# Scatter tables, first loads and one square root: a reordering in a fused graph-network kernel

## The chip, the cores and the metric

The kernel runs on one core of a Trainium2 chip. A core has five instruction queues that run at the same time and meet only through semaphores: TensorE (PE in the profile; it reads its weights in a step of its own, PEld), VectorE (DVE), ScalarE (ACT), GpSimd (POOL) and SyncE (SP, which here issues transfers only). Transfers are carried by 16 DMA engines. The metric is the time of one execution on the device in microseconds, the median of several runs.

## The reference

100,000 nodes have 128 features each; 25,000 edges have 64 features, a source and a destination node, and are sorted by destination.

```python
def ref(x, src, dst, edge_attr, W1, b1, W2, b2, U1, c1, U2, c2):
    h   = maximum(layernorm(x), 0)                         # no scale, no shift
    m   = relu(concat([h[src], edge_attr], 1) @ W1 + b1) @ W2 + b2
    agg = segment_sum(m, dst, num_segments=100000)
    u   = relu(concat([h, agg], 1) @ U1 + c1) @ U2 + c2
    return x + u
```

All is float32.

## The kernel before

The work goes in 49 groups. A group holds 2,048 nodes as 16 rows of tiles, `xin[r]` (128 partitions x 16 x 128), and 512 edges as 4 tiles. Every node is first computed as if no edge pointed to it (for these, agg is 0): normalised, transposed in four quarters (`bT`), multiplied by `U1a` (`bP`), evicted by ScalarE with a ReLU (`uT`, four evictions `evac_u`), multiplied by `U2` into `bO`, added to `xin` by VectorE (`add_out`) and stored to `out`. The edges of a group gather the source and the destination rows of `x` (`xs`, `xd`; four indirect transfers of 128 rows each), go through the message network, and a scan along the sorted edges (`run`, line 875) sums the messages of one destination. The last edge of each destination holds the finished sum; its row is computed in `bE`, added to `xd` (`v_oute`), and written over the node's row of `out` by four indirect transfers, the scatter. Edges that are not the last one of their destination get an index out of range and are dropped.

Each engine has its order written out by hand, and nothing else sets it. GpSimd does the gathers and scatters: in round g it gathers group g + 2 and then scatters group g − 1, and the first 16 gathers (line 403) use a small table made from the first 1,024 indices. A scatter has three conditions: the table `row_idx` (tested once, in round 1), the group's edge rows, and the landed store of the group's node rows, which the scatter must not be overtaken by:

```python
if g == 1:
    pool.wait_ge(s_idx, 2)
    pool.wait_ge(s_late_flag, 1)
    late = pool.value_load(flags[0:1, 1:2])
if g > 0:
    pool.wait_ge(v_oute, g)
    pool.wait_ge(s_store[(g - 1) % R], 16 * ((g - 1) // R + 1))
    scatter(g - 1, row_idx)
```

VectorE takes the statistics of the next group's rows (line 687), makes variance and reciprocal square root of the group after (`ln_...`; ScalarE gives the root, line 588), normalises 9 of the 16 node rows (line 757), and does the additions, bias seeds and the scan. ScalarE normalises the other 7 node rows (line 559) and all edge rows (line 572) and empties the PSUM banks. The scatter tables `out_idx` and `row_idx` need the rows `wf` and the count of late edges `bad_sum` (`end_rows`, VectorE in group 0), a transpose on TensorE in group 1, and two copies with a flag (`scatter_tables`, VectorE in group 1). SyncE issues the loads of the node tiles (`load_x`), edge features, the mask of the scan, and the stores. The very first node load goes out on ScalarE's queue. All setup (weights, products of weights, index tables) stands ahead of group 0 on each engine.

Of the kernel before, what the change touches and what calls it, by code (L numbers as in the profile page):

```python
# [6 lines left out]
def bass_preln_gnn(  # L7
# [33 lines left out]
    ACT = mybir.ActivationFunctionType  # L41
# [6 lines left out]
    T = 16  # L48
# [31 lines left out]
    with ctx:  # L80
# [179 lines left out]
        def _(sp):  # L260
            def load_x(base, s):
                sp.dma_start(xin[s][:, :, :], node_rows(x, base)).then_inc(s_x[s], 16)
# [17 lines left out]
            load_keys(dst)  # L280
            load_src(src)
# [46 lines left out]
            load_x(GN, 1)  # L328
            load_attr(GE, 1)
            load_x(2 * GN, 2)  # L330

            sp.wait_ge(s_mrow, 1)
            sp.dma_start(mask_dram, mrow[:, :]).then_inc(s_mstore, 16)
            sp.wait_ge(s_mstore, 16)
            load_mask(0, 0)
            load_mask(1, 1)

# [214 lines left out]
        def _(act):  # L552
# [24 lines left out]
            act.dma_start(xin[0][:, :, :], node_rows(x, 0)).then_inc(s_x[0], 16)  # L577
# [21 lines left out]
            for n in range(2):  # L599
                act.wait_ge(s_ends_ps, n + 1)  # L600
                nc.scalar.activation(in_idx[:, :, n, :].rearrange("p g c -> p c g"),
                                     bO[n][:, 0:C * G].rearrange("p (c g) -> p c g", c=C), ACT.Copy).then_inc(s_in_idx, 1)
            root(0, slice(0, T + C))
# [15 lines left out]
            def group(i, k):  # L619
# [25 lines left out]
                if g > 0:  # L645
                    act.wait_ge(v_out, Q * g)
                    nc.scalar.activation(quad_of(bO[1]), c2_quad, ACT.Copy).then_inc(a_seed, 1)
                if more:
                    root(g + 2)
                norm_tiles(s, k % R, range(T - 1, T))  # L650
                evac_u(g, 2)
# [20 lines left out]
        def _(dve):  # L672
# [113 lines left out]
            V_.tensor_tensor(out=mrow[:, :], in0=d_cur, in1=d_prev, op=ALU.is_equal).then_inc(s_mrow, 1)  # L786
# [31 lines left out]
            def end_rows():  # L818

                V_.tensor_tensor(out=same_next, in0=d_cur, in1=d_next, op=ALU.is_equal).then_inc(s_idc, 1)  # L820
                V_.tensor_scalar(bound[:, :], gidx[:, :], float(GN), float(GN), ALU.mult, ALU.add).then_inc(s_idc, 1)
                V_.tensor_scalar(lastg[:, :], gidx[:, :], float(LAST), float(FAR), ALU.is_equal, ALU.mult).then_inc(s_idc, 1)
                dve.wait_ge(s_idc, 4)
                V_.tensor_scalar(bound[:, :], bound[:, :], float(NODE_LAST), lastg[:, 0:1], ALU.min, ALU.add).then_inc(s_idc, 1)
                dve.wait_ge(s_ends, 2)
                V_.scalar_tensor_tensor(out=wf, in0=same_next, scalar=float(FAR), in1=df,
                                        op0=ALU.mult, op1=ALU.add).then_inc(s_idf, 1)
                dve.wait_ge(s_idc, 5)
                V_.tensor_scalar(bad, df, bound[:, 0:1], None, ALU.is_ge).then_inc(s_idc, 1)
                dve.wait_ge(s_idc, 6)  # L830
                V_.reduce_sum(bad_sum[:, 1:2], bad, axis=AX.X).then_inc(s_bad, 1)

            def scatter_tables():
                dve.wait_ge(s_idx_ps, 1)
                V_.tensor_copy(out_idx[:, :, :].rearrange("p g c -> p c g"),
                               bE[:, 0:C * G].rearrange("p (c g) -> p c g", c=C)).then_inc(s_idx, 1)
                dve.wait_ge(s_late_ps, 1)
                V_.tensor_copy(flags[0:1, 1:2], late_ps[0:1, :]).then_inc(s_late_flag, 1)
                V_.tensor_scalar(skip[:, :], late_ps, 1.0, float(FAR), ALU.min, ALU.mult).then_inc(s_skip, 1)
                dve.wait_ge(s_skip, 1)  # L840
                V_.tensor_scalar(row_idx[:, :, :].rearrange("p g c -> p c g"),
                                 bE[:, 0:C * G].rearrange("p (c g) -> p c g", c=C), skip[:, 0:1], None, ALU.add).then_inc(s_idx, 1)
# [9 lines left out]
            def group(i, k):  # L852
# [13 lines left out]
                if more:  # L866
# [9 lines left out]
                                      ALU.mult, ALU.add).then_inc(v_run, 1)  # L876
                if more:
                    ln_inverse(g + 2)
# [14 lines left out]
                if g == 0:  # L893
                    end_rows()
                if g == 1:
                    scatter_tables()
# [19 lines left out]
        def _(pe):  # L916
# [61 lines left out]
            def group(i, k):  # L978
# [42 lines left out]
                if g == 1:  # L1021
                    pe.wait_ge(v_oute, 1)
                    pe.wait_ge(s_idf, 1)
                    index_columns(wf, bE).then_inc(s_idx_ps, 1)
                    pe.wait_ge(s_bad, 2)
                    mm(late_ps, ones[0:G, :], bad_sum[:, 1:2], start=True, stop=True).then_inc(s_late_ps, 1)
# [12 lines left out]
                def update_edges():  # L1039
                    wait(pe, v_oute, g)  # L1040
                    if g == 0:
                        pe.wait_ge(s_starts, 1)
                    if g == 1:
                        pe.wait_ge(s_idx, 2)
                        pe.wait_ge(s_late_flag, 1)
                    bias(bE, g)
                    pe.wait_ge(a_ue, g + 1)
                    output(bE, ueT, False).then_inc(p_oute, 1)
# [35 lines left out]
```

## Time and profile before

| what | value |
|---|---|
| median of 3 runs | 802.09 us (801.16 to 802.75) |
| profiled execution | 805.23 us, span of its instructions 803.4 us |
| busy share of the span | TensorE 93%, VectorE 91%, ScalarE 83%, GpSimd 72% |
| GpSimd | 599 instructions, nearly all of them indirect transfers |
| mean DMA rate | 207 GB/s |
| mean granted clock of TensorE | 0.988 of full |

The time of an execution is somewhat longer than the span, which runs from the first to the last instruction on the core. The busy shares are averages: they tell how full an engine is, not which of them sets the end. For that one looks at waits and at the chain of work that ended last.

### The profile page before, as it was taken

How to read it: one execution, taken by the hardware profiler on the slowest of the kernel's cores; microseconds unless marked ns; L12 is line 12 of the kernel's file. 1: busy time of each engine (PE TensorE's matmuls, PEld its weight loads, DVE VectorE, ACT ScalarE, POOL GpSimd, SP SyncE). 2: the span in 40 equal slices, each digit the busy share in tenths (PEclk: the TensorE clock that was granted, in tenths of full speed). 3: DMA queues.
4: the chain of work that ended last, by engine and by line, in shares of the span. 5: the costliest groups of instructions: out<-in, count | busy, mean ns of one | idle time of the engine just before them, and what ended most of it. 6: DMA issues, size and time to landing. Idle time of an engine off the chain costs nothing.

```text
span 803.4 us, 15333 instructions
## 1 busy us (share of the span) xinstructions
PE 745.4 (93%) x4193; PEld 548.1 (68%) x4242; DVE 733.7 (91%) x2687; ACT 665.3 (83%) x1480; POOL 574.6 (72%) x599
## 2 busy tenths in 40 slices
PE   1789999999999999999999999999999989999982
PEld 1467777777767767777766766777777667777662
DVE  4899999999989989999999999999999989999861
ACT  2678989989888978998988888898889879898871
POOL 5726777777777777777777777777777777777732
PEclk9999999999999999999999999999999999999997
DMA  7344666665666656666567666657657665766421
GB/s 233 122 164 163 228 207 213 240 228 193 235 236 196 220 205 232 193 246 235 190 235 242 196 218 225 228 193 251 226 191 247 234 195 212 247 217 204 173 98 57
DMA packets 75262, 166.01 MB, mean 207 GB/s; under 512 B 39404, under 2 KB 46852, under 8 KB 62764
## 3 DMA queue, kind: packets, MB, share of 16 engines
q1 hardware_dynamic: 54780, 127.48, 44.8%
q0 software_dynamic: 18816, 36.12, 15.3%
q10 hardware_dynamic: 1584, 1.44, 0.7%
q8 instruction: 35, 0.57, 0.3%
q14 instruction: 47, 0.39, 0.1%
HBM read 90.59 MB, written 76.86 MB: 208 GB/s over the span
## 4 chain that ended last, share of the span: by engine, by line
POOL 56%; issue 30%; PE 6%; DVE 3%; DMA 3%; POOLq 0%; ACT 0%; SPq 0%; DVEq 0%
POOL out_dram L504 21%; POOL xs L499 18%; POOL xd L499 16%; PE bO L962 2%; PE bP L949 1%; PE bT L940 1%; POOL xs L403 1%; DMA xd<-in_x_dram,first_idx 1%; DMA xd<-in_x_dram,in_idx 1%; POOL xd L403 1%; DMA run<-in_dst_dram 1%; DVE xin L850 0%; DVE y L757 0%; POOLq L504 0%; DVE st L687 0%
## 5 line engine op out<-in xcount | busy, mean ns | idle before, releaser
L504 POOL DMA_INDIRECT out_dram<-xd,row_idx x192 | 191.1, 995 | 86.2 <-issue 74.0
L499 POOL DMA_INDIRECT xs<-in_x_dram,in_idx x188 | 183.1, 974 | 57.3 <-issue 56.4
L499 POOL DMA_INDIRECT xd<-in_x_dram,in_idx x188 | 179.9, 957 | 58.9 <-issue 56.1
L962 PEld LDWEIGHTS bO<-U,uT 128*128 128x128 f32 x1568 | 196.1, 193 | 27.9 <-issue 27.4
L962 PE MATMUL bO<-U,uT 128*128 128x128 f32 x1568 | 210.7, 278 | 0.9
L949 PE MATMUL bP<-hT,U1a 128*128 128x512 f32 x392 | 206.4, 608 | 0.9
L559 ACT ACTIVATE y<-xin,shift,rstd 128x128 f32<-128x128 f32 x344 | 158.9, 491 | 0.0
L687 DVE BATCH_NORM_STATS2 st<-xin 128x6 f32<-128x128 f32 x784 | 155.8, 274 | 0.0
L616 ACT ACTIVATE uT<-bP,c 128x512 f32<-128x512 f32 x196 | 133.4, 681 | 23.3 <-PE bP L949 23.3
L940 PE MATMUL bT<-ident,y 128*128 128x128 f32 x784 | 121.3, 278 | 27.5 <-ACT y L559 16.5
L850 DVE TENSOR_TENSOR xin<-bO,xin 128x512 f32<-128x512 f32 x196 | 133.0, 679 | 9.3 <-PE bO L962 9.3
L757 DVE TENSOR_SCALAR y<-xin,mean,rstd 128x128 f32<-128x128 f32 x440 | 129.2, 356 | 5.9 <-DVE rstd L737 0.9
L940 PEld LDWEIGHTS bT<-ident,y 128*128 128x128 f32 x784 | 90.9, 142 | 60.3 <-ACT y L559 37.8
L554 ACT ACTIVATE hT<-bT 128x512 f32<-128x512 f32 x196 | 115.2, 588 | 7.8 <-PE bT L940 7.8
L572 ACT ACTIVATE ys<-xs,shift,rstd 128x128 f32<-128x128 f32 x196 | 80.8, 482 | 31.4 <-DVE shift L748 31.4
L949 PEld LDWEIGHTS bP<-hT,U1a 128*128 128x128 f32 x392 | 67.6, 193 | 53.7 <-issue 53.1
L754 DVE COPY bO<-c 128x512 f32<-128x512 f32 x146 | 101.1, 692 | 1.7
L572 ACT ACTIVATE yd<-xd,shift,rstd 128x128 f32<-128x128 f32 x196 | 85.5, 490 | 0.0
L687 DVE BATCH_NORM_STATS2 st<-xs 128x6 f32<-128x128 f32 x196 | 42.1, 276 | 25.1 <-DMA xd<-in_x_dram,in_idx 18.9
L875 DVE TENSOR_TENSOR_SCAN run<-mask,run,bM 128x512 f32<-128x512 bf16 x49 | 62.2, 1269 | 0.5 <-PE bM L1018 0.5
L962 PEld LDWEIGHTS bE<-U,ueT 128*128 128x128 f32 x392 | 51.5, 191 | 1.8
L1016 PE MATMUL bM<-zT,V 128*128 128x512 f32 x98 | 50.0, 592 | 2.6
(109 smaller groups left out, 886.0 us busy)
## 6 DMA issues: line engine op xcount, KB each, us to landing
xin<-in_x_dram SPq DMA_DIRECT2D x48, 1024.0 KB
out_dram<-xin SPq DMA_DIRECT2D x48, 1024.0 KB, 4.2
erow_dram<-xd SPq DMA_DIRECT2D x48, 256.0 KB
ea<-in_edge_attr_dram SPq DMA_DIRECT2D x49, 128.0 KB, 3.1
mask<-mask_dram SPq DMA_DIRECT2D x49, 128.0 KB, 3.3
out_dram<-xd,row_idx POOLq DMA_INDIRECT x192
xs<-in_x_dram,in_idx POOLq DMA_INDIRECT x188
xd<-in_x_dram,in_idx POOLq DMA_INDIRECT x188
```

The costliest lines, as they stand in the source:

```text
L499: pool.indirect_dma_start(t[:, c, :], None, x, bass.IndirectOffsetOnAxis(in_idx[:, g, n, c:c + 1], 0)).then_inc(s_src[g % R], 16)
L504: pool.indirect_dma_start(out, bass.IndirectOffsetOnAxis(table[:, g, c:c + 1], 0), xd[g % R][:, c, :], None, bounds_check=NODES - 1, oob_i ...
L554: return nc.scalar.activation(o, i, ACT.Relu, scale=SQD)
L559: last = nc.scalar.activation(y[s][:, j, :], xin[r][:, j, :], ACT.Identity, scale=rstd[s][:, j:j + 1], bias=shift[s][:, j:j + 1])
L572: last = nc.scalar.activation(tile[s][:, k, :], t[:, k, :], ACT.Identity, scale=rstd[s][:, T + j:T + j + 1], bias=shift[s][:, T + j:T + j ...
L616: nc.scalar.activation(uT[k][:, :, :].rearrange("d c p -> d (c p)"), bP[0][:, :], ACT.Relu, bias=c1[:, 0:1]).then_inc(a_u, 1)
L687: last = nc.vector.bn_stats(st[:, j, :], t[:, k, :])
L757: return V_.tensor_scalar(y[s][:, k, :], xin[r][:, k, :], mean[s][:, k:k + 1], rstd[s][:, k:k + 1], ALU.subtract, ALU.mult)
L850: V_.tensor_tensor(out=o, in0=bO[q % 2][:, :], in1=o, op=ALU.add).then_inc(v_out, 1)
L940: last = nc.tensor.transpose(bank[:, k * P:(k + 1) * P], t, ident[:, :])
L949: mm(bP[0][:, :], U1a[:, :], h[:, :], start=True, stop=True).then_inc(p_pre, 1)
L962: last = mm(bank[:, c * D:(c + 1) * D], u[:, c, :], U2[:, :], start=False, stop=c == 3, skip_group_check=seeded)
```

## The change

Three things move. (1) The scatter tables are made in group 0: VectorE makes `wf` and `bad_sum` at the end of its setup, and needs one column for the count; TensorE transposes in group 0, behind its third update; VectorE makes the flag and the skip value behind the scan of group 0; ScalarE does the two big copies into `out_idx` and `row_idx`. The mask row `mrow` also goes to ScalarE, as 1 − `first`. (2) The first node load moves from the head of ScalarE's queue to SyncE's, behind the index rows and the keys; the second waits until the first four source gathers have landed and stands behind the edge features and the mask's store, the third waits for the first destination gathers. (3) In every group ScalarE's square root moves behind the last of its node rows and the third eviction.

```diff
@@ SyncE
             load_keys(dst)
+            load_x(0, 0)
             load_src(src)
...
             load_attr(0, 0)
-            load_x(GN, 1)
             load_attr(GE, 1)
-            load_x(2 * GN, 2)
-
             sp.wait_ge(s_mrow, 1)
             sp.dma_start(mask_dram, mrow[:, :]).then_inc(s_mstore, 16)
+            sp.wait_ge(s_xs0, C * 16)
+            load_x(GN, 1)
             sp.wait_ge(s_mstore, 16)
             load_mask(0, 0)
             load_mask(1, 1)
+            sp.wait_ge(s_src[0], landed(0))
+            load_x(2 * GN, 2)
@@ ScalarE
-            act.dma_start(xin[0][:, :, :], node_rows(x, 0)).then_inc(s_x[0], 16)
...
+            act.wait_ge(s_firsts, 1)
+            nc.scalar.activation(mrow[:, :], first, ACT.Copy, scale=-1.0, bias=1.0).then_inc(s_mrow, 1)
             root(0, slice(0, T + C))
...
-                if more:
-                    root(g + 2)
                 norm_tiles(s, k % R, range(T - 1, T))
                 evac_u(g, 2)
+                if more:
+                    root(g + 2)
+                if g == 0:
+                    act.wait_ge(s_idx_ps, 1)
+                    act.wait_ge(s_skip, 1)
+                    act.wait_ge(s_late_flag, 1)
+                    nc.scalar.activation(out_idx[:, :, :].rearrange("p g c -> p c g"),
+                                         bE[:, 0:C * G].rearrange("p (c g) -> p c g", c=C), ACT.Copy).then_inc(s_idx, 1)
+                    nc.scalar.activation(row_idx[:, :, :].rearrange("p g c -> p c g"),
+                                         bE[:, 0:C * G].rearrange("p (c g) -> p c g", c=C), ACT.Identity,
+                                         bias=skip[:, 0:1]).then_inc(s_idx, 1)
                 act.wait_ge(p_hT, Q * g + 4)
@@ VectorE
-            V_.tensor_tensor(out=mrow[:, :], in0=d_cur, in1=d_prev, op=ALU.is_equal).then_inc(s_mrow, 1)
...
-            def end_rows():
-
-                V_.tensor_tensor(out=same_next, in0=d_cur, in1=d_next, op=ALU.is_equal).then_inc(s_idc, 1)
...
-                V_.tensor_scalar(bad, df, bound[:, 0:1], None, ALU.is_ge).then_inc(s_idc, 1)
-                dve.wait_ge(s_idc, 6)
-                V_.reduce_sum(bad_sum[:, 1:2], bad, axis=AX.X).then_inc(s_bad, 1)
-
-            def scatter_tables():
...
+            V_.tensor_tensor(out=same_next, in0=d_cur, in1=d_next, op=ALU.is_equal).then_inc(s_idc, 1)
...
+            V_.tensor_scalar(bad_sum[:, 1:2], d_cur[:, GE - 1:GE], bound[:, 0:1], None, ALU.is_ge).then_inc(s_bad, 1)
+
+            def late_rows():
+
                 dve.wait_ge(s_late_ps, 1)
+                V_.tensor_scalar(skip[:, :], late_ps, 1.0, float(FAR), ALU.min, ALU.mult).then_inc(s_skip, 1)
                 V_.tensor_copy(flags[0:1, 1:2], late_ps[0:1, :]).then_inc(s_late_flag, 1)
...
                                       ALU.mult, ALU.add).then_inc(v_run, 1)
+                if g == 0:
+                    late_rows()
...
-                if g == 0:
-                    end_rows()
-                if g == 1:
-                    scatter_tables()
@@ TensorE
                 update(g, 2, hT[0])
-                if g == 1:
-                    pe.wait_ge(v_oute, 1)
+                if g == 0:
+                    pe.wait_ge(s_starts, 1)
                     pe.wait_ge(s_idf, 1)
                     index_columns(wf, bE).then_inc(s_idx_ps, 1)
```

## Rows read from the trace of the kernel before

**Rows 1.** The chain that ended last, whole span: its shares by engine.

```profile
POOL 56%; issue 30%; PE 6%; DVE 3%; DMA 3%; POOLq 0%; ACT 0%; SPq 0%; DVEq 0%
```

**Rows 2.** Timeline, GpSimd: start us, us, instruction, [idle before it, and what ended it].

```profile
7.46 1.23 POOL L403 DMA_INDIRECT xs<-in_x_dram,first_idx  x1 [5.47 <-DVE first_idx L680]
...
26.55 0.94 POOL L403 DMA_INDIRECT xd<-in_x_dram,first_idx  x1 [0.30 <-issue]
...
46.71 0.94 POOL L499 DMA_INDIRECT xd<-in_x_dram,in_idx  x1 [0.30 <-issue]
63.83 1.02 POOL L504 DMA_INDIRECT out_dram<-xd,row_idx  x1 [16.18 <-issue]
```

**Rows 3.** Tile row_idx, who waited for it: us in all, times.

```profile
  POOL out_dram L504: 16.2, 1
```

**Rows 4.** Windows, one stretch: busy us (x instructions) by engine, PEclk, DMA share, GB/s.

```profile
63.80:756.90 693.10, 678.70 (x3854) 500.28 (x3898) 664.88 (x2439) 607.53 (x1356) 526.96 (x540) 1.00 0.64 218
```

**Rows 5.** Timeline, VectorE, the scans of two neighbouring groups.

```profile
147.99 1.27 DVE L875 TENSOR_TENSOR_SCAN run<-mask,run,bM 128x512 f32<-128x512 bf16 x1
...
162.89 1.27 DVE L875 TENSOR_TENSOR_SCAN run<-mask,run,bM 128x512 f32<-128x512 bf16 x1
```

**Rows 6.** Timeline, VectorE, from the start into group 1.

```profile
8.80 3.17 DVE L687 BATCH_NORM_STATS2 st<-xin 128x6 f32<-128x128 f32 x16
...
17.93 0.88 DVE L687 BATCH_NORM_STATS2 st<-xs 128x6 f32<-128x128 f32 x4 [5.37 <-DMA xs<-in_x_dram,first_idx]
...
24.06 0.83 DVE L687 BATCH_NORM_STATS2 st<-xd 128x6 f32<-128x128 f32 x4
...
34.23 0.87 DVE L687 BATCH_NORM_STATS2 st<-xs 128x6 f32<-128x128 f32 x4 [0.76 <-DMA xd<-in_x_dram,first_idx]
...
42.30 0.67 DVE L820 TENSOR_TENSOR flat<-flat 49x512 f32<-49x512 int32 x1
...
44.98 1.48 DVE L757 TENSOR_SCALAR y<-xin,mean,rstd 128x128 f32<-128x128 f32 x5
...
61.39 0.50 DVE L835 CAST out_idx<-bE 128x196 int32<-128x196 f32 x1
...
62.39 1.34 DVE L757 TENSOR_SCALAR y<-xin,mean,rstd 128x128 f32<-128x128 f32 x5
```

**Rows 7.** Timeline, SyncE's queue: the issue of transfers.

```profile
3.33 0.32 SPq L273 DMA_DIRECT2D ueT<-in_src_dram  x1
...
48.16 0.35 SPq L358 DMA_DIRECT2D out_dram<-xin  x1
...
52.02 0.34 SPq L262 DMA_DIRECT2D xin<-in_x_dram  x1
...
65.57 0.35 SPq L358 DMA_DIRECT2D out_dram<-xin  x1
```

**Rows 8.** The chain that ended last in order of time, its first and last stretch.

```profile
1.34 4.33 DMA run<-in_dst_dram
...
788.02 2.05 DMA out_dram<-xin
...
790.93 0.34 POOL out_dram L504
```

**Rows 9.** Line 403, the first gathers: time to landing.

```profile
DMA to landing us min/median/max: 2.6/4.6/6.3
```

**Rows 10.** Windows of 1 us, TensorE alone: busy us, PEclk, DMA share, GB/s.

```profile
47.00:48.00 1.00, 1.00 (x5) 0.50 0.23 66
```

**Rows 11.** Timeline, TensorE, group 0.

```profile
37.81 0.66 PE L940 MATMUL bT<-ident,y 128*128 128x128 f32 x4 [3.18 <-ACT y L559]
```

**Rows 12.** Timeline, ScalarE, a free-running group and the tail.

```profile
149.37 0.59 ACT L554 ACTIVATE hT<-bT 128x512 f32<-128x512 f32 x1
...
765.74 0.22 ACT L588 ACTIVATE st_root<-st_v 128x24 f32<-128x24 f32 x1 [3.83 <-DVE st_v L718]
```

**Rows 13.** Line 875, the scan: duration ns min/median/max, first and last start.

```profile
L875 DVE TENSOR_TENSOR_SCAN run<-mask,run,bM x49: 1256/1270/1280, 37.6 to 782.0; 128x512 f32<-128x512 bf16 x49
```

More of the change, by code:

```diff
@@ L647, in group @@
                     nc.scalar.activation(quad_of(bO[1]), c2_quad, ACT.Copy).then_inc(a_seed, 1)
+                norm_tiles(s, k % R, range(T - 1, T))
+                evac_u(g, 2)
                 if more:
                     root(g + 2)
-                norm_tiles(s, k % R, range(T - 1, T))
-                evac_u(g, 2)
+                if g == 0:
[7 more added lines that the diff above has]
+                                         bias=skip[:, 0:1]).then_inc(s_idx, 1)
                 act.wait_ge(p_hT, Q * g + 4)
@@ L816, in _ @@
             V_.tensor_copy(bias_parts[64:65, :], c2_rest2[64:65, :]).then_inc(s_c2, 1)
-            def end_rows():
-                V_.tensor_tensor(out=same_next, in0=d_cur, in1=d_next, op=ALU.is_equal).then_inc(s_idc, 1)
[L821 to L828, printed above, removed]
-                V_.tensor_scalar(bad, df, bound[:, 0:1], None, ALU.is_ge).then_inc(s_idc, 1)
-                dve.wait_ge(s_idc, 6)
-                V_.reduce_sum(bad_sum[:, 1:2], bad, axis=AX.X).then_inc(s_bad, 1)
@@ L833, in scatter_tables @@
-            def scatter_tables():
-                dve.wait_ge(s_idx_ps, 1)
-                V_.tensor_copy(out_idx[:, :, :].rearrange("p g c -> p c g"),
-                               bE[:, 0:C * G].rearrange("p (c g) -> p c g", c=C)).then_inc(s_idx, 1)
+            V_.tensor_tensor(out=same_next, in0=d_cur, in1=d_next, op=ALU.is_equal).then_inc(s_idc, 1)
+            V_.tensor_scalar(bound[:, :], gidx[:, :], float(GN), float(GN), ALU.mult, ALU.add).then_inc(s_idc, 1)
+            V_.tensor_scalar(lastg[:, :], gidx[:, :], float(LAST), float(FAR), ALU.is_equal, ALU.mult).then_inc(s_idc, 1)
@@ new lines, in _ @@
+            dve.wait_ge(s_idc, 4)
+            V_.tensor_scalar(bound[:, :], bound[:, :], float(NODE_LAST), lastg[:, 0:1], ALU.min, ALU.add).then_inc(s_idc, 1)
+            dve.wait_ge(s_ends, 2)
+            V_.scalar_tensor_tensor(out=wf, in0=same_next, scalar=float(FAR), in1=df,
+                                    op0=ALU.mult, op1=ALU.add).then_inc(s_idf, 1)
+            dve.wait_ge(s_idc, 5)
+            V_.tensor_scalar(bad_sum[:, 1:2], d_cur[:, GE - 1:GE], bound[:, 0:1], None, ALU.is_ge).then_inc(s_bad, 1)
@@ L837, in scatter_tables @@
+            def late_rows():
                 dve.wait_ge(s_late_ps, 1)
+                V_.tensor_scalar(skip[:, :], late_ps, 1.0, float(FAR), ALU.min, ALU.mult).then_inc(s_skip, 1)
                 V_.tensor_copy(flags[0:1, 1:2], late_ps[0:1, :]).then_inc(s_late_flag, 1)
[L839 to L842, printed above, removed]
@@ L1041, in update_edges @@
                     if g == 0:
-                        pe.wait_ge(s_starts, 1)
-                    if g == 1:
                         pe.wait_ge(s_idx, 2)
```

## The prediction

> **What bounds the kernel now.** I read the chain that ended last first. It gives GpSimd 56% of the span and "issue" 30% [rows 1]: for most of the time the end hangs on one gather or scatter following another on GpSimd's queue. Then I asked whether that queue ever stops. In its timeline 0.30 us stand between any two instructions, with one exception: the last gather that has no condition starts at 46.71 and takes 0.94, and the next instruction, the first scatter, starts at 63.83, after 16.18 us [rows 2]. The view of the tile `row_idx` names what it waited for: the scatter table [rows 3]. From there to 756.9 us GpSimd ran 540 instructions in 693.1 us [rows 4], 1.2835 us each, 15.40 us for the twelve of a group, so no pause of weight is left in them. The compute engines are quicker: where nothing is late, the scans of two neighbouring groups on VectorE stand 14.90 us apart [rows 5]. The group rate from 63.8 us on is therefore GpSimd's, and the end is its resume time, 45 such rounds, and a tail of two groups. What resumes GpSimd earlier moves the end one for one, until compute, at 14.90 against 15.40, is the later one.
>
> **The change, part by part.**
>
> *Scatter tables.* They are made from 61.39 to 62.39 in group 1 [rows 6], and that holds GpSimd until 63.83. Made in group 0 they are ready near 40 us and no longer last. What is late next, the code says: the scatter of group 0 also waits for that group's edge rows and for the landed store of its output. The store is issued at 48.16, and the load queued behind its landing starts at 52.02 [rows 7], so it lands within 3.9 us. From such a landing to the scatter that it frees, the end of the chain shows 0.86 us (788.02 + 2.05 to 790.93) [rows 8]. With nothing else moved the scatter would start near 52.0 + 0.9 = 52.9: a gain of 10.9.
>
> *First loads.* The 1 MB load of the first node tile no longer goes ahead of the two small index loads. The second of these lands 4.33 us after its issue at 1.34 [rows 8]. How quickly it lands alone no row shows; bounds are the 2.6 us of the quickest gather [rows 9] and no gain. I take 3.0, so it lands at 4.3 and the first gather starts at 6.1 instead of 7.46. Gathers follow at (26.55 − 7.46)/15 = 1.27 us [rows 2], the fourth starts at 9.9. In the old order it landed at 17.93, 6.6 us after its start, and VectorE idled 5.37 us for it [rows 6], with the second and third node loads just ahead of it on the DMA engines. These now wait for that very landing. Gathers land after 2.6/4.6/6.3 us (least, median, most) [rows 9]; I take 4.2, so 14.1. The first node load itself stands behind the keys in SyncE's queue now, near 3.3 where the source load was [rows 7]; with the 3.9 us of an equal store it lands near 7.2. VectorE began on that tile at 8.80, for 3.17 us [rows 6]; even 2 us late its statistics are covered by the gather until 14.1.
>
> VectorE then needs 24.06 − 17.93 = 6.1 us [rows 6], less about 0.6 for the mask row that goes to ScalarE, to come to the destination rows: 19.6. The last gather of these, the eighth, starts at 15.0, beside the second node load, which 14.1 releases. The case of a gather beside such a load is the one that starts at 26.55 [rows 2] and holds VectorE until 34.23 [rows 6], 7.7 us. The median would give 19.6, that one 22.7. I take 5.6, so 20.6 instead of 24.06: 3.5 earlier.
> The Trainium skill ("DMA: Bandwidth & Descriptors", Queues, rings and completion order) says that each DMA engine takes turns between the queues that have work, packet by packet. By that rule the new order only moves the collision from the source gathers to the destination gathers; the 7.7 us agree, and with them in full the sum below would be 2.1 smaller.
>
> *Group 0.* From the destination rows to the store's issue it takes 48.16 − 24.06 = 24.1 now. Out go the 2.7 us of `end_rows` (42.30 to 44.98) and the 0.76 us of waiting at 34.23 [rows 6], since its gather has the head start. In come some 1.7 us of the same rows in the setup (the last two 512-wide passes, about 1 us by the 0.67 of the pass at 42.30, shrink to one column) and 0.2 for the flag and the skip value behind the scan: 22.5. On ScalarE the two table copies, 0.5 us each as VectorE's of that shape at 61.39, stand behind the scan and hold up the third transposed quarter, the edge activations and the fourth eviction by 0.6 to 1.5 us. VectorE comes to its last addition 2.5 us sooner, and both come out together: I cost the copies at nothing, and at 1.0 if that cover is gone. So the store goes out at 20.6 + 22.5 = 43.1, lands at 47.0, and the first scatter starts at 47.9. GpSimd, from 6.1 on, is through with its 32 gathers at 46.3; its long wait shrinks to about 1.6 us. That is 15.9 earlier.
>
> *Group 1.* Its store followed after 65.57 − 48.16 = 17.4 [rows 7]; without the 1.0 us of tables 16.4. The second scatter can start at 43.1 + 16.4 + 3.9 + 0.9 = 64.3, against 47.9 + 15.4 = 63.3 by GpSimd's own pace: 1.0 lost, 14.9 left. From group 2 on compute's period is the shorter, and no store is late again. One more term: TensorE was granted half its clock, the 1.2 GHz level, from 47 to 48 us [rows 10], after a pause for late rows. In the new group 0 it pauses some 4 us while ScalarE waits for the scan and copies; such a spell would lengthen the way to the store by about 1.5. After the 3.18 us pause that ended at 37.81 [rows 11] matmuls ran at full length, so I charge a quarter: 0.4.
>
> *The square root.* In a free-running group ScalarE is through its third eviction at 149.37 [rows 12], and the scan, behind which the reciprocal needs the root, ends at 147.99 + 1.27 = 149.26 [rows 5]. Behind the eviction the 0.22 us root [rows 12] ends at 149.6: VectorE waits 0.4 us in each group. TensorE has some room to run ahead and gives back about half. The compute period becomes 15.1, at most 15.3, still under 15.40, and I cost it at nothing; if GpSimd were no cover, 48 times 0.2 to 0.4 would be 10 to 20 us. Where a gather is late it helps: in the last but one group ScalarE stood 3.83 us in front of the root [rows 12], with a row and an eviction behind it that were ready. That counts once, in the tail. VectorE's chain there stays as it is, so between 0 and 3.8 I take 0.4.
>
> **Sum.** 14.9 − 0.4 + 0.4 = 14.9 us. The profiled execution took 805.23 (span 803.4); one like it should take 790.3. The median of the runs is 802.09, 3.1 lower, so 787.2; I say 787.
>
> **Rivals.**
> 1. *The start is late all the same*: destination gathers 7.7 us, half clock in full, the copies uncovered. With 2.1 + 1.1 + 1.0 off, the gain is 10.7, with index loads no quicker 9.3: 791 to 793. For it speaks that GpSimd is done by 48 in any case, so that all rests on group 0's store.
> 2. *Compute becomes the bound.* The first scan stood at 37.6 and the last at 782.0 [rows 13]. The first comes at 20.6 + (37.6 − 24.1) − 0.8 + 1.7 = 35.0, the second about 17 later, then 47 periods: at 15.1 the last is at 762, with GpSimd as the bound at 782 − 15 = 767. At 15.3 compute is later, at 771, and the gain is 11; at 15.45 it is 4. Against it: only part of the root's wait should come through. 791 to 798.
> 3. *Slower.* The same mechanism with its price in full: the root behind the eviction delays the reciprocal by 0.42 and the next transposed quarter, behind it on ScalarE, by 0.22, and the two come on top of each other in every group. From a period of (782 − 52)/47 = 15.53 on, 0.63 above 14.90, the change loses; the two prices just reach that point, and at 15.6 the time is 805.
> 4. *No change*: the resume moves and the end doesn't, as periods near 15.5 eat it: within 0.2% of 802.
>
> **How the numbers follow.** The forecast (784.5 to 790) has 0.70, rivals 1 and 2 have 0.11 each, rivals 3 and 4 0.04 each. About 0.2% is what a measurement of this kernel can tell from no change. Faster: 0.70 + 0.11 + 0.11 = 0.92; same 0.04; slower 0.04. The low end adds the quickest bounds (index loads 0.4, source and destination gathers 1.0 each, no late store in group 1 1.0): 18.3 or 783.8; I go to 783.5. The high end takes in rival 1 and the first half of rival 2: 794.
>
> **What would show it.** The first gather near 6 instead of 7.46; the first source statistics near 14; GpSimd's longest wait 1 to 4 us, ended by the landing of the first output store and not by `row_idx`; the first scatter near 48, the second near 64; from there again 1.28 us for each GpSimd instruction, and VectorE now and then still waiting for a late gather (if it never does, compute is the bound, and rival 2 or 3 holds). Scans of free-running groups 15.0 to 15.3 apart, with a short wait ahead of each reciprocal. The prediction is wrong if the first scatter comes after 51, or if scatters wait for output stores beyond group 2.

## The result and the profile after

| | before | after |
|---|---|---|
| median | 802.42 us (4 runs, 801.16 to 803.00) | 796.65 us (4 runs, 795.59 to 797.75) |
| profiled execution (span) | 805.23 (803.4) us | 797.75 (796.0) us |

The ratio is 0.9928, with a 95% interval of 0.9911 to 0.9945: faster by 0.7%, 5.8 us, where 15 us were forecast. Line numbers in the new kernel are a little higher: the root is line 589, the scan 877, the scatter 506, the reciprocal 736.

The chain that ended last, shares by engine, answers to [rows 1]:

```profile
PE 84%; ACT 9%; DVE 2%; issue 2%; DMA 1%; POOL 0%; ACTq 0%; POOLq 0%; DVEq 0%
```

GpSimd had 56% of it and now has next to none; TensorE has it nearly all. The waits say the same from the other side (us in all, times, longest):

```profile
POOL out_dram L506 <- DMA out_dram<-xin: 34.6, 6, 10.2
...
DVE st_r L736 <- ACT st_root L589: 17.5, 49, 1.8
```

GpSimd waits six times for the landing of an output store, and VectorE's reciprocal 49 times for ScalarE's root. VectorE has no wait for gathered rows left: gathers are no longer late, because GpSimd is no longer the one behind. By the prediction's own sign ("if it never does, compute is the bound") that is rival 2, and the measured 796.65 lies in its 791 to 798. Of the two signs of being wrong, the first scatter came in time (50.09, with 51 as the limit), but scatters wait for output stores beyond group 2: for 0.96 us at 697.68, and three times in the tail, where the kernel before waits twice.

GpSimd's timeline, for [rows 2]:

```profile
4.48 1.13 POOL L405 DMA_INDIRECT xs<-in_x_dram,first_idx  x1 [2.49 <-DVE first_idx L692]
...
50.09 1.02 POOL L506 DMA_INDIRECT out_dram<-xd,row_idx  x1 [5.12 <-DMA out_dram<-xin]
...
68.30 1.01 POOL L506 DMA_INDIRECT out_dram<-xd,row_idx  x1 [3.12 <-DMA out_dram<-xin]
```

The second scatter in the kernel before:

```profile
79.11 1.02 POOL L504 DMA_INDIRECT out_dram<-xd,row_idx  x1 [0.30 <-issue]
```

The first gather starts 3.0 us earlier than before, the first scatter 13.7, the second, at 68.30, 10.8 earlier. Both now wait for an output store to land. SyncE's queue, for [rows 7]: store of group 0, store of group 1, the load behind the landing of that.

```profile
45.33 0.34 SPq L360 DMA_DIRECT2D out_dram<-xin  x1
...
61.70 0.34 SPq L360 DMA_DIRECT2D out_dram<-xin  x1
...
67.43 0.34 SPq L262 DMA_DIRECT2D xin<-in_x_dram  x1
```

VectorE, for [rows 6]: statistics of the source rows, the first reciprocal, statistics of the destination rows; and the three additions ahead of store 0. Neither statistics have a wait ahead of them.

```profile
12.73 0.86 DVE L699 BATCH_NORM_STATS2 st<-xs 128x6 f32<-128x128 f32 x4
...
16.12 0.28 DVE L736 RECIPROCAL st_r<-st_root 128x20 f32<-128x20 f32 x1 [1.76 <-ACT st_root L589]
...
19.66 0.84 DVE L699 BATCH_NORM_STATS2 st<-xd 128x6 f32<-128x128 f32 x4
...
40.97 0.69 DVE L852 TENSOR_TENSOR xin<-bO,xin 128x512 f32<-128x512 f32 x1 [0.57 <-PE bO L962]
43.71 0.69 DVE L905 TENSOR_TENSOR xd<-bE,xd 128x512 f32<-128x512 f32 x1 [2.05 <-PE bE L962]
44.60 0.69 DVE L852 TENSOR_TENSOR xin<-bO,xin 128x512 f32<-128x512 f32 x1 [0.20 <-PE bO L962]
```

The waits in the last three lines are new: 2.82 us for TensorE in front of store 0, where the prediction saw none. TensorE itself, and then its granted clock in windows of 1 us (the last three columns are PEclk, DMA share, GB/s), for [rows 11] and [rows 10]:

```profile
32.31 1.06 PE L962 MATMUL bO<-U,uT 128*128 128x128 f32 x8
37.18 2.04 PE L949 MATMUL bP<-hT,U1a 128*128 128x512 f32 x2 [3.81 <-ACT hT L556]
39.02 1.91 PE L962 MATMUL bO<-U,uT 128*128 128x128 f32 x8
```

```profile
37.00:38.00 1.00, 0.82 (x1) 0.50 (x2) 1.00 (x5) 1.00 (x4) 0.70 (x2) 0.50 0.83 155
...
42.00:43.00 1.00, 1.00 (x6) 0.99 (x5) 0.00 (x0) 1.00 (x3) 0.70 (x2) 0.50 0.17 49
```

After a pause of 3.81 us for the relu `hT` the eight matmuls into `bO` take 1.91 us where they took 1.06, and the granted clock is 0.50, the 1.2 GHz level, in each window from 37 to 43 us. ScalarE holds that relu behind the two table copies:

```profile
35.73 0.52 ACT L659 ACTIVATE out_idx<-bE 128x196 int32<-128x196 f32 x1 [1.71 <-DVE flags L844]
36.04 0.57 ACT L661 ACTIVATE row_idx<-bE,skip 128x196 int32<-128x196 f32 x1
36.39 0.64 ACT L556 ACTIVATE hT<-bT 128x512 f32<-128x512 f32 x1
```

Two neighbouring groups in the steady part on VectorE, for [rows 5], and the scan's first and last start, for [rows 13]:

```profile
298.89 1.27 DVE L877 TENSOR_TENSOR_SCAN run<-mask,run,bM 128x512 f32<-128x512 bf16 x1
300.50 0.30 DVE L736 RECIPROCAL st_r<-st_root 128x24 f32<-128x24 f32 x1 [0.33 <-ACT st_root L589]
...
314.21 1.27 DVE L877 TENSOR_TENSOR_SCAN run<-mask,run,bM 128x512 f32<-128x512 bf16 x1
```

```profile
L877 DVE TENSOR_TENSOR_SCAN run<-mask,run,bM x49: 1256/1269/1280, 34.2 to 774.6; 128x512 f32<-128x512 bf16 x49
```

The scans stand 15.32 apart where they stood 14.90, and the reciprocal between them waits 0.33 for the root. The first scan came 3.4 us earlier than before and the last one 7.4. (The traced execution of the kernel before was 2.8 us above its median, the one of after 1.1; so 7.4 in the traces goes with 5.8 in the medians.)

### The profile page after: what moved, and what is told of

Its sections match the earlier page's. It is cut to its first block, busy times and chain, and to the rows that moved or that the text cites. A ratio compares the mean times of both kernels' runs of the same rounds, so it can differ in the third digit from the quotient of the medians.

```text
span 796.0 us, 15382 instructions
## 1 busy us (share of the span) xinstructions
PE 752.7 (95%) x4242; PEld 550.7 (69%) x4242; DVE 735.0 (92%) x2683; ACT 662.6 (83%) x1483; POOL 573.3 (72%) x599
## 3 DMA queue, kind: packets, MB, share of 16 engines
q0 software_dynamic: 18816, 36.12, 15.3%
## 4 chain that ended last, share of the span: by engine, by line
PE 84%; ACT 9%; DVE 2%; issue 2%; DMA 1%; POOL 0%; ACTq 0%; POOLq 0%; DVEq 0%
PE bP L949 22%; PE bO L962 18%; PE bT L940 14%; PE bE L962 5%; PE bP L999 5%; PE bM L1018 5%; PE bM L1016 5%; PE bP L1002 5%; ACT uT L619 4%; ACT hT L556 3%; PE bE L956 1%; PE bM L940 1%; PE bM L1014 1%; DMA b<-in_L_gnn_msg_b_dram 1%; ACT st_root L589 1%
## 5 line engine op out<-in xcount | busy, mean ns | idle before, releaser
L506 POOL DMA_INDIRECT out_dram<-xd,row_idx x192 | 193.2, 1006 | 85.3 <-issue 57.0
L501 POOL DMA_INDIRECT xd<-in_x_dram,in_idx x188 | 177.5, 944 | 57.3 <-issue 57.0
L769 DVE TENSOR_SCALAR y<-xin,mean,rstd 128x128 f32<-128x128 f32 x440 | 130.8, 358 | 5.5 <-DVE rstd L749 0.5
L962 PE MATMUL bE<-U,ueT 128*128 128x128 f32 x392 | 52.3, 277 | 0.0
L999 PE MATMUL bP<-eaT,W1b 128*128 128x256 f32 x196 | 50.4, 380 | 0.0
```

The source lines that it names most:

```text
L501: pool.indirect_dma_start(t[:, c, :], None, x, bass.IndirectOffsetOnAxis(in_idx[:, g, n, c:c + 1], 0)).then_inc(s_src[g % R], 16)
L506: pool.indirect_dma_start(out, bass.IndirectOffsetOnAxis(table[:, g, c:c + 1], 0), xd[g % R][:, c, :], None, bounds_check=NODES - 1, oob_i ...
L769: return V_.tensor_scalar(y[s][:, k, :], xin[r][:, k, :], mean[s][:, k:k + 1], rstd[s][:, k:k + 1], ALU.subtract, ALU.mult)
L962: last = mm(bank[:, c * D:(c + 1) * D], u[:, c, :], U2[:, :], start=False, stop=c == 3, skip_group_check=seeded)
```

## The experiments

Each ratio is to runs of the kernel before taken beside the run, on the same chip; their median was 802.8 to 804.5 us there, against 802.4 above. So differences between rows come out a little differently by medians and by ratios, and both are given. In short:

| run | what it is | median, us | ratio to before (95%) |
|---|---|---|---|
| e1 | after, root back in its old place | 788.93 | 0.9816 (0.9781 to 0.9851) |
| e2 | after, root between last row and third eviction | 788.88 | 0.9812 (0.9786 to 0.9838) |
| e3 | before, only the root moved | 802.94 | 0.9984 (0.9965 to 1.0003) |
| e4 | after, group 0's relu ahead of root and copies | 793.78 | 0.9868 (0.9845 to 0.9891) |
| e5 | before, only the tables in group 0 | 792.80 | 0.9871 (0.9842 to 0.9899) |
| e6 | before, only the first loads | 797.41 | 0.9947 (0.9927 to 0.9968) |
| e7 | e2's root with e4's group 0 | 785.66 | 0.9781 (0.9760 to 0.9802) |
| e8 | e7, square root's table loaded early | 784.17 | 0.9776 (0.9759 to 0.9793) |
| e9 | e4, root behind the relu in all groups | 816.85 | 1.0157 (1.0125 to 1.0188) |
| e10 | e7 with a second, idle root | 785.22 | 0.9757 (0.9724 to 0.9789) |

Two theories of the missing 9 us stood against each other at first. A: the root's new place lengthens every group's period, and that is what the gain went into. B: the start, spoilt by the table copies and the half clock in group 0, took it.

### e1 and e2: the root, and which of its two steps

e1, against after:

```diff
+                if more:
+                    root(g + 2)
                 norm_tiles(s, k % R, range(T - 1, T))
                 evac_u(g, 2)
-                if more:
-                    root(g + 2)
```

e2, against after:

```diff
                 norm_tiles(s, k % R, range(T - 1, T))
+                if more:
+                    root(g + 2)
                 evac_u(g, 2)
-                if more:
-                    root(g + 2)
```

> The changed kernel with only the square root put back ahead of ScalarE's last row. Theory (the root's new place lengthens every group): scans 14.90 us apart again instead of 15.35, VectorE waits for late gathers again, GpSimd is the bound from the second scatter on. That scatter stays near 68, against 79.1 in the kernel before, so the gain rises from 5.8 to about 11 us: 791. Rival (the 15.35 has another cause, such as the transfers): scans stay 15.3 apart and the time stays at 796.6.

> The changed kernel with the root behind ScalarE's last row but ahead of the third eviction. Theory (what costs is the eviction in front of the root, which waits for TensorE, not the row): scans 14.9 apart, 791 as with the root put back, and up to 1 us less, since the last row no longer waits when a gather is late. Rival (the row in front of the root is enough to make it late): about 15.1 between scans, some 793 to 796.

Both gain 14 to 15 us on before, 7.7 more than after by the medians and 9 by the ratios; at 788.9 both are 2 us under the 791 expected. VectorE's scans and the reciprocal in e2:

```profile
126.46 1.26 DVE L877 TENSOR_TENSOR_SCAN run<-mask,run,bM 128x512 f32<-128x512 bf16 x1
127.64 0.27 DVE L736 RECIPROCAL st_r<-st_root 128x24 f32<-128x24 f32 x1
...
141.37 1.27 DVE L877 TENSOR_TENSOR_SCAN run<-mask,run,bM 128x512 f32<-128x512 bf16 x1
```

14.91 apart, and the reciprocal 1.18 behind the scan's start, with no wait. In e1 the scans are as far apart. So theory A holds, and of the two things that the root was moved past it is the third eviction that costs; the row costs nothing. VectorE waits for gathers again (13.0 us in e1, 10.9 in e2), the sign that GpSimd is the bound.

e1 showed something else by the way. Its table copies stand where they stand in after and hold up the same relu, but TensorE's pause falls into two, and the clock stays at 1.00 in each window from 33 to 44 us. TensorE, a window and SyncE in e1:

```profile
34.70 0.66 PE L940 MATMUL bT<-ident,y 128*128 128x128 f32 x4 [2.62 <-ACT y L561]
...
37.43 1.10 PE L949 MATMUL bP<-hT,U1a 128*128 128x512 f32 x2 [1.18 <-ACT hT L556]
```

```profile
38.00:39.00 1.00, 1.00 (x8) 0.76 (x7) 0.97 (x3) 1.00 (x4) 0.94 (x1) 1.00 0.87 232
```

```profile
42.61 0.34 SPq L360 DMA_DIRECT2D out_dram<-xin  x1
...
58.58 0.34 SPq L360 DMA_DIRECT2D out_dram<-xin  x1
...
64.74 0.34 SPq L262 DMA_DIRECT2D xin<-in_x_dram  x1
```

TensorE gets the relu even a little later than in after (37.43 against 37.18), and store 0 goes out at 42.61 instead of 45.33. In e2, with one pause of 3.50 us, the clock is 0.54, 0.50, 0.50 and 0.76 in the windows from 38 to 42 us, and store 0 goes out at 43.98. So it is not how long the copies hold TensorE up that makes after late, but the clock that follows: 2.7 us of store 0. It also means that e1 and e2 mend a part of theory B with theory A, since they move the root in group 0 too: their second scatters start at 65.61 and 65.12, 2.7 and 3.2 us ahead of after's. The pair that differs in the root alone is e4 and e7, below.

### e3: the root alone on the kernel before

```diff
-                if more:
-                    root(g + 2)
                 norm_tiles(s, k % R, range(T - 1, T))
                 evac_u(g, 2)
+                if more:
+                    root(g + 2)
```

> The kernel before with only the root moved behind the last row and the third eviction. Theory (15.35 from the root, but hidden while GpSimd at 15.40 is the bound): scans 15.35 apart, hardly a wait for gathers; the last scan at about 56.3 + 47 x 15.35 = 777.7 by compute, 782 by GpSimd, so 802 plus or minus 1. Rival (the root's price comes on top of GpSimd's rounds): 805 or more, up to 820.

No difference can be told (0.9965 to 1.0003), although the price is there in full. VectorE in e3:

```profile
303.89 1.27 DVE L875 TENSOR_TENSOR_SCAN run<-mask,run,bM 128x512 f32<-128x512 bf16 x1
305.46 0.30 DVE L724 RECIPROCAL st_r<-st_root 128x24 f32<-128x24 f32 x1 [0.30 <-ACT st_root L588]
...
319.22 1.27 DVE L875 TENSOR_TENSOR_SCAN run<-mask,run,bM 128x512 f32<-128x512 bf16 x1
```

15.33 apart, with the wait in front of the reciprocal, as in after. But GpSimd's first scatter is still at 64.28, and compute at 15.3 just keeps up with rounds that took 15.40 on average before (here they take 15.32, in step with the scans): the last scan is at 778.9, where it was at 782.0 before, in an execution 2.8 us above the median. Alone, the step looks free; it is level with the bound.

### e4: group 0's relu ahead of the root and the copies

```diff
                 evac_u(g, 2)
+                if g == 0:
+                    act.wait_ge(p_hT, Q * g + 4)
+                    relu_scaled(hT[1][:, :], bT[1][:, :]).then_inc(a_hT, 1)
                 if more:
                     root(g + 2)
...
-                act.wait_ge(p_hT, Q * g + 4)
-                relu_scaled(hT[1][:, :], bT[1][:, :]).then_inc(a_hT, 1)
+                if g > 0:
+                    act.wait_ge(p_hT, Q * g + 4)
+                    relu_scaled(hT[1][:, :], bT[1][:, :]).then_inc(a_hT, 1)
```

> The changed kernel with one thing else: in group 0 ScalarE empties the third transposed quarter ahead of the root and of the two table copies. Theory (the copies hold up TensorE for 3.8 us in group 0, and the half clock that follows delays group 0's store): the pause and the half clock there are gone, the first store is issued near 42 instead of 45.3, the first scatter near 47 instead of 50.1, the second near 65 instead of 68.3; with compute as the bound at 15.35 the end comes 3 us earlier, 793.6. Rival (the copies were covered, as I had put it in the prediction, and VectorE sets the store): the store moves by less than 0.5 us, 796.6.

As expected: 2.9 us better than after by the medians and 4.8 by the ratios, with the period still 15.32. TensorE, SyncE and GpSimd in e4:

```profile
34.37 1.13 PE L953 MATMUL bP<-hT,U1a 128*128 128x512 f32 x2 [1.57 <-DVE bO L770]
...
37.84 0.66 PE L944 MATMUL bT<-ident,y 128*128 128x128 f32 x4 [1.45 <-DVE y L773]
```

```profile
42.20 0.34 SPq L360 DMA_DIRECT2D out_dram<-xin  x1
```

```profile
62.95 1.02 POOL L506 DMA_INDIRECT out_dram<-xd,row_idx  x1 [0.30 <-issue]
```

The pauses are 1.57 and 1.45 us, the clock stays at 1.00, and store 0 goes out 22.55 us behind the destination statistics (19.65 in e4): the 22.5 of the prediction. The second scatter comes 5.35 us earlier than in after. So theory B holds too, for the smaller part.

### e5 and e6: tables alone, loads alone

e5 is before with part (1) of the change, but the mask row still on VectorE; against e1, which has parts (1) and (2):

```diff
-            load_x(0, 0)
             load_src(src)
...
             load_attr(0, 0)
+            load_x(GN, 1)
             load_attr(GE, 1)
+            load_x(2 * GN, 2)
...
+            act.dma_start(xin[0][:, :, :], node_rows(x, 0)).then_inc(s_x[0], 16)
```

e6 is before with these lines the other way round, and the mask row on ScalarE as in after:

```diff
+            act.wait_ge(s_firsts, 1)
+            nc.scalar.activation(mrow[:, :], first, ACT.Copy, scale=-1.0, bias=1.0).then_inc(s_mrow, 1)
             root(0, slice(0, T + C))
```

> The kernel before with the scatter tables made in group 0 and copied on ScalarE; the loads and the root as before. Theory (each part shifts GpSimd's start, and from there rounds of 15.4 us set the end): the destination statistics stay at 24.1 us, so the first scatter comes some 4.4 us later than the 47.7 of the run with both parts, at about 52, the second at about 70 instead of 79.2: a gain of 9 to 10 us, 793 to 794 us. Rival (the copies only stop TensorE, and the earlier start is given back in group 0 and 1): no gain, 800 us or more. Rival (the tables are the whole change): 789 us.

> The kernel before with the first loads ordered by need (the x tile of group 0 on SyncE's queue, the later two behind the first gathers, the first column of the mask made on ScalarE); tables on VectorE in group 1 and the root as before. Theory: the first scatter still waits for the tables of group 1 and comes as much earlier as the destination statistics do, at 59.5 to 60.5 us instead of 63.83; rounds of 15.4 us from there: a gain of 3.4 to 4.4 us, 799 to 800 us. Rival (the loads are hidden behind the wait for the tables): 803 us, no change. Rival (the two parts are worth the same each): 796 us.

The first scatter in e5, on GpSimd, then in e6:

```profile
51.81 1.02 POOL L504 DMA_INDIRECT out_dram<-xd,row_idx  x1 [2.49 <-DMA out_dram<-xin]
```

```profile
57.37 1.02 POOL L506 DMA_INDIRECT out_dram<-xd,row_idx  x1 [12.57 <-issue]
```

The tables bring 10.0 us, as expected, though e5's second scatter, at 67.31, was 2.7 ahead of its expectation. The loads bring 5.4; together in e1 14.7, so they nearly add up, as two shifts of one start should. e6 gained 1.0 us more by the medians than its expectation allowed (by the ratio, 4.3, it is inside), and its first scatter was 2.1 us ahead of it: the tables of group 1 were ready at 56.1 us, 6.5 earlier than before, though the destination statistics came only 4.3 earlier (19.74). Most of the rest is two waits of VectorE that the kernel before has and e6 has not: 0.76 at 34.23 for a gather [rows 6], and 1.06 at 54.43 for TensorE, behind a stretch of low clock from 46 to 50 us that e6 doesn't have either.

### e7 and e8: the version that beats both

e7, against after:

```diff
                 norm_tiles(s, k % R, range(T - 1, T))
+                if g > 0 and more:
+                    root(g + 2)
                 evac_u(g, 2)
-                if more:
-                    root(g + 2)
                 if g == 0:
+                    act.wait_ge(p_hT, Q * g + 4)
+                    relu_scaled(hT[1][:, :], bT[1][:, :]).then_inc(a_hT, 1)
+                    root(g + 2)
                     act.wait_ge(s_idx_ps, 1)
...
-                act.wait_ge(p_hT, Q * g + 4)
-                relu_scaled(hT[1][:, :], bT[1][:, :]).then_inc(a_hT, 1)
+                if g > 0:
+                    act.wait_ge(p_hT, Q * g + 4)
+                    relu_scaled(hT[1][:, :], bT[1][:, :]).then_inc(a_hT, 1)
 # e8 has, besides, ahead of ScalarE's first copy:
+            act.wait_ge(v_init, 4)
+            nc.scalar.activation(st_root[:, 0:1], ones_b[:, 0:1], ACT.Sqrt)
```

> The kernel after with both of its faults mended: the root of groups 1 and on between the last row and the third eviction, and in group 0 the relu that TensorE waits for ahead of root and copies. Theory (two separate costs, one a place in the round, the other once in group 0): store 0 at 42.2 us, second scatter at 62.5 to 63.0 us, scans 14.9 us apart and GpSimd's 15.40 us the bound: 786 to 787 us. Rival (one cost seen twice: with the root mended, TensorE has slack and catches up what group 0 lost): 789 us, as with the root alone mended.

> As the run before, and one square root of a constant ahead of ScalarE's first copy, so that the load of the square root's table (1.28 us at 14.59 us, for which VectorE waits 1.8 us) is done while ScalarE waits for its first data. Theory: root of group 0 1.3 us earlier, at 14.6 us, store 0 0.8 to 1.3 us earlier, GpSimd's rounds too: 785 to 786 us. Rival (the destination gathers or the flags are the next to be late): same as the run before within 0.3 us.

The second and the third scatter in e7, on GpSimd:

```profile
63.16 1.01 POOL L506 DMA_INDIRECT out_dram<-xd,row_idx  x1 [0.66 <-issue]
...
78.47 1.02 POOL L506 DMA_INDIRECT out_dram<-xd,row_idx  x1 [0.30 <-issue]
```

This is where the prediction had put the change: second scatter near 64, rounds of 15.3 from there (15.39 on average), 785.66 us. By the medians it is 11.0 us faster than after, and the parts are 7.7 (e2) and 2.9 (e4); by the ratios to before it is 11.8, and the parts 9.3 and 4.8. So these are two costs and not one seen twice, though by the ratios they overlap by some two microseconds, as e2's share in group 0 lets one expect. e4 and e7 differ in nothing but the root's place from group 1 on, and their second scatters start at 62.95 and 63.16: the root alone is worth 8.1 us by the medians, 7.0 by the ratios.

In e7, as in after, ScalarE loads a table for 1.28 us right ahead of the first square root (at 14.66), and VectorE waits for that. In e8 it loads a table once instead of twice, and the reciprocal of group 0 starts at 14.55 instead of 16.20. VectorE's reciprocal and GpSimd's second scatter in e8:

```profile
14.55 0.28 DVE L742 RECIPROCAL st_r<-st_root 128x20 f32<-128x20 f32 x1 [0.34 <-ACT st_root L589]
```

```profile
61.53 1.02 POOL L506 DMA_INDIRECT out_dram<-xd,row_idx  x1 [0.30 <-issue]
```

The second scatter is 1.6 us earlier than in e7, and the median 1.5 lower. The two ratios can't be told apart by their intervals; the traces show the step.

### e9 and e10: which of two waits is the price

In after the root stands in front of two things: VectorE's reciprocal, and the relu that TensorE waits for. e9 takes the second away and makes the first worse; e10 leaves the reciprocal in time and holds up the relu with a root of constants that nobody reads.

e9, against after (e4's order of group 0 in all groups):

```diff
                 evac_u(g, 2)
+                act.wait_ge(p_hT, Q * g + 4)
+                relu_scaled(hT[1][:, :], bT[1][:, :]).then_inc(a_hT, 1)
                 if more:
                     root(g + 2)
...
-                act.wait_ge(p_hT, Q * g + 4)
-                relu_scaled(hT[1][:, :], bT[1][:, :]).then_inc(a_hT, 1)
```

e10, against e7:

```diff
                 if g > 0:
+                    nc.scalar.activation(spare[:, :], ones_b[:, 0:NT], ACT.Sqrt)
                     act.wait_ge(p_hT, Q * g + 4)
                     relu_scaled(hT[1][:, :], bT[1][:, :]).then_inc(a_hT, 1)
```

> The root moved one place further back in every group: behind the third eviction and the relu of the transposed quarter, which group 0 of the run with the quarter first has already. TensorE's transposed quarter is no longer held up by the root, VectorE's reciprocal waits longer. Theory A (the price of the root's place is the late reciprocal: VectorE, then the shift, then the source rows' activations come later): the wait ahead of the reciprocal grows from 0.33 to about 0.8 us, scans 15.65 to 15.85 apart instead of 15.33, 808 to 818 us. Theory B (the price is the held-up third update of TensorE): scans 14.9 to 15.0 apart, 787 to 789 us. Both in equal parts: 15.3 to 15.5, 793 to 800 us.

> The best placement (root ahead of the third eviction, group 0 with the quarter first) with a second square root of the same size on constants, whose result nobody reads, between the third eviction and the relu from group 1 on: TensorE is held up as in the changed kernel, VectorE isn't. Theory A (late reciprocal): free-running scans 14.9 apart as without it, 785.7 us. Theory B (held-up third update): free-running scans 15.05 to 15.35 apart, VectorE's waits for gathers fewer, and the time 785.7 to 787 us, as GpSimd's 15.40 covers.

VectorE in e9, then in e10:

```profile
145.10 1.27 DVE L877 TENSOR_TENSOR_SCAN run<-mask,run,bM 128x512 f32<-128x512 bf16 x1
147.18 0.30 DVE L736 RECIPROCAL st_r<-st_root 128x24 f32<-128x24 f32 x1 [0.81 <-ACT st_root L589]
...
160.90 1.27 DVE L877 TENSOR_TENSOR_SCAN run<-mask,run,bM 128x512 f32<-128x512 bf16 x1
```

```profile
139.24 1.26 DVE L883 TENSOR_TENSOR_SCAN run<-mask,run,bM 128x512 f32<-128x512 bf16 x1
140.42 0.27 DVE L742 RECIPROCAL st_r<-st_root 128x24 f32<-128x24 f32 x1
...
154.16 1.27 DVE L883 TENSOR_TENSOR_SCAN run<-mask,run,bM 128x512 f32<-128x512 bf16 x1
```

e9 has scans 15.80 apart and is slower than before; e10's are 14.92 apart in the lines shown and its time is e7's. The held-up relu is not quite free: over the twelve rounds behind the fourth scan e10's stand 14.99 apart on average and e7's 14.92. So the price is the late reciprocal, which e9 makes later and e10 leaves in time, but for less than 0.1 us. It passes through one for one. From the scan's start to the reciprocal's it is 1.18 in e2 and the period 14.91; in after 1.61, 0.43 more, and the period 0.41 longer; in e9 2.08, 0.90 more, and the period 0.89 longer.

The reason can be read from one free-running group of the kernel before, in a view that is in no row of the prediction: its window, busy us (x instructions) of PE, PEld, DVE, ACT, POOL, then PEclk, DMA share and GB/s.

```profile
147.99:162.89 14.90, 14.82 (x86) 11.00 (x86) 14.65 (x56) 13.46 (x31) 11.24 (x13) 1.00 0.67 227
```

TensorE is busy for 14.82 of 14.90 us and VectorE for 14.65: 0.08 and 0.25 us of room at most, wherever in the group they lie, for a wait of 0.4. (The ends of matmuls are modelled in a profile, so TensorE's figure is the weaker of the two.) VectorE's 0.25 are no waits, either: its timeline shows none from scan to scan, only small steps between instructions. The same window in after, from scan to scan:

```profile
298.89:314.21 15.32, 15.11 (x87) 11.10 (x86) 14.74 (x55) 13.37 (x30) 11.67 (x13) 1.00 0.66 213
```

VectorE's work is nearly the same, 14.74; what it doesn't fill has grown from 0.25 to 0.58, by the wait of 0.33 ahead of the reciprocal, the only one in VectorE's group (in e9 it is the one of 0.81). The 0.43 are this wait and some 0.1 by which the reciprocal used to start ahead of the scan's end. That a wait costs its full length because VectorE has no other wait to give up for it is read from these views; the runs show the cost.

## Why the prediction was wrong

**What held.** GpSimd's resume set the end, and the tables held it up: with the tables alone (e5) the time falls by 10.0 us against the 10.9 worked out for them. The first gather came at 4.48 (6.1 foreseen, 5.7 at best): the index load was used 1.35 us after its issue, under the 2.6 that the sum took for the quickest. The source statistics came at 12.73 (14.1) and the destination statistics at 19.66 (20.6). That the last is so near is in part luck: VectorE needed 6.9 us between the two and not 5.5, since it waited 1.76 for the first root and the table load ahead of it, which the sum doesn't have, and it didn't wait for the destination gathers at all, for which the sum has 1.0. By the Trainium skill's rule of turns between queues ("DMA: Bandwidth & Descriptors", Queues, rings and completion order) these gathers could have been held up by the second node load. When they landed no view here shows; VectorE found them there. From the destination statistics to store 0 it takes the 22.5 of the sum where the clock doesn't fall (e4), and from store 0 to store 1 16.37 (16.4). By their own length the table copies, costed at nothing, cost at most 42.61 − 42.20 = 0.4: e1 has them ahead of the relu and e4 behind it, both at full clock.

**First failed step: the square root.** "TensorE has some room to run ahead and gives back about half. The compute period becomes 15.1, at most 15.3, still under 15.40, and I cost it at nothing". The reciprocal is late by 0.43, as foreseen. Nothing of that is given back: the period is 15.32 and not 15.1. And 15.40 was no cover for it once GpSimd's start had moved. Before, GpSimd began its rounds so late that compute had room to be slow all the way: in e3, with the same period, the last scan is at 778.9, about where GpSimd's rounds put it anyway. The change moves GpSimd's second scatter by 10.8 us, which would put the last scan at 782.0 − 10.8 = 771.2, but the first scan by only 3.2 against e3 (37.5 to 34.2), which puts it at 775.7 by compute; it came at 774.6. Rival 2 had this mechanism: its 35.0 + 17 + 47 × 15.32 gives 772.0. Taking the step back is worth 7 to 8 us where nothing else differs (e4 and e7), and 7.7 to 9 with what it does in group 0 (e1 and e2).

**Second failed step: the clock.** "I charge a quarter: 0.4". It came in full and for longer: 0.50 from 37 to 43 us, and store 0 was 2.7 us later than in e1, where TensorE gets the relu no sooner. The quarter was taken from one pause of 3.18 us [rows 11] after which matmuls ran at full length; here the pause was 3.81 us. The full price of 1.5 was short, too: the prediction shows one window of the old spell [rows 10], which lasted from 46 to 50 us.

**A third, smaller:** the load behind store 1's landing started 5.7 us after the store's issue (61.70 to 67.43), where 3.9 was foreseen; the second scatter was late by 4.0 in all, 2.2 by store 0 (45.33 against 43.1) and 1.8 by this. In e1 it took 6.2 us. What this store meets was not tried and stays open.

The two costs had been written down apart, the clock as one of three in rival 1 and the root as rival 2, with 0.11 each, as if only one rival could come. They came together; of the other two costs of rival 1 the late gathers did not come, and the copies by themselves cost at most 0.4. With both mended (e7) the time is 1.3 us from the forecast; the high end of the range, 794, took in rival 1 and half of rival 2.

## What to carry to other kernels

Before costing a small wait at nothing "because the engine has room", take the window of one free-running round and read each engine's busy time against its length: at 14.65 to 14.82 of 14.90 us there was no room here, and a wait went into the period as it stood. When a change moves the start of the engine that bounds, every cost that was hidden behind that bound has to be priced again, against the new start; a step that measures as no change alone (e3) can cost 7 to 8 us beside the step that uncovers it (e4 and e7). And put one-off work, such as table copies in the first group, behind what TensorE waits for, even if the copies are short.

## What was not expected of the hardware

A pause of TensorE of 3.50 (e2) or 3.81 us (after) was followed by a granted clock of about 0.50, for some 3 and 6 us; two pauses at the same place, 2.62 and 1.18 us (e1), 3.80 in all, were followed by none. At the lower level the two matmuls of an update take 2.04 us instead of 1.10, and the six microseconds set the store back by 2.7. But the length of a pause alone doesn't tell what follows. The kernel before ran at full clock behind 3.18 us [rows 11] and fell to 0.50, from 46 to 50 us, with a pause of 2.05:

```profile
46.13 1.11 PE L940 MATMUL bT<-ident,y 128*128 128x128 f32 x4 [2.05 <-DVE y L757]
```

e6 has one of 2.19 at 41.15 in the same place of group 0, and its clock stayed at 1.00. So that two shorter pauses are safe is not shown. Why the stretch lasted twice as long in after as in e2 was not tried; each trace is one execution, and whether the others fell for as long is not shown (the mean granted clock was 0.988 in the traced one of after, 0.990 to 0.992 in its other three).
